# Every fourth state of a Mamba scan: its drive made by GpSimd in SBUF, its decays kept in PSUM

**Profile.** One profiled execution on the slowest core, in us unless ns is written; L12 is line 12 of the kernel. 1 busy time (PEld: TensorE's weight loads), 2 busy tenths in 40 slices (PEclk: granted clock), 3 DMA queues, 4 the chain that ended last, 5 costly groups with the idle time before them and its releaser, 6 DMA issues.

```text
span 1996.9 us, 23771 instructions
## 1 busy us (share of the span) xinstructions
PE 1624.3 (81%) x8720; PEld 722.3 (36%) x8752; DVE 998.5 (50%) x1386; ACT 859.3 (43%) x1371; POOL 303.4 (15%) x136
## 2 busy tenths in 40 slices
PE   5788887787798777867888877867987778899998
PEld 1244442332344422422444423422444324444343
DVE  6833348638624359359333487376243594422221
ACT  5433436245344354254334362363343551444444
POOL 1600004304300006006000034033000060000000
PEclk8999998998999999999999989989999999999999
DMA  6000000000000000000000000000000000000000
GB/s 251 1 6 1 1 1 0 4 2 1 6 0 2 2 0 1 4 1 0 6 1 1 1 0 4 2 1 6 1 1 1 1 0 1 1 0 6 5 0 11
DMA packets 3114, 16.69 MB, mean 8 GB/s; under 512 B 464, under 2 KB 976, under 8 KB 2256
## 3 DMA queue, kind: packets, MB, share of 16 engines
q0 software_dynamic: 576, 8.39, 1.0%
q1 hardware_dynamic: 2416, 6.71, 1.0%
HBM read 14.05 MB, written 1.05 MB: 8 GB/s over the span
## 4 chain that ended last, share of the span: by engine, by line
PE 55%; DVE 23%; POOL 8%; ACT 7%; issue 6%; DMA 0%; another core or an unknown queue 0%; POOLq 0%; DVEq 0%; ACTq 0%; SPq 0%
PE ps L384 11%; PE ps L401 11%; POOL arena L276 8%; DVE arena L907 7%; PE ps L477 5%; DVE ps L901 4%; PE ps L455 4%; PE ps L500 3%; DVE mx L959 3%; PE ps L328 2%; PE ps L481 2%; PE ps L299 2%; PE ps L314 2%; PE ps L287 2%; PE ps L305 1%
## 5 line engine op out<-in xcount | busy, mean ns | idle before, releaser
L328 PE MATMUL ps<-arena,pw 128*128 128x512 f32 x512 | 267.6, 647 | 104.8 <-POOL arena L276 104.8
L276 POOL TENSOR_TENSOR arena<-arena,sq 128x1024 f32<-128x1024 f32 x64 | 150.5, 2352 | 1260.6 <-DVE arena L907 1259.8
L907 DVE TENSOR_TENSOR_SCAN arena<-dA,ps 128x1024 f32<-128x1024 f32 x128 | 292.6, 2286 | 4.4
L384 PE MATMUL ps<-arena,moe_out 128*128 128x512 f32 x512 | 268.4, 606 | 13.7 <-ACT arena L727 13.7
L727 ACT ACTIVATE arena<-ps 128x512 f32<-128x512 f32 x256 | 152.5, 597 | 277.3 <-PE ps L401 277.2
L943 DVE TENSOR_TENSOR arena<-ps,arena 128x512 f32<-128x512 f32 x64 | 44.3, 692 | 333.8 <-ACT arena L719 293.8
L959 DVE TENSOR_REDUCE mx<-ps 128x16 f32<-128x2048 f32 (+1 forms) x64 | 119.5, 1867 | 160.3 <-PE ps L455 160.3
L762 ACT ACTIVATE arena<-ps 128x512 f32<-128x512 f32 (+1 forms) x256 | 136.7, 593 | 143.2 <-PE ps L481 63.6
L709 ACT ACTIVATE dA<-shared,a_neg 128x508 f32<-128x508 f32 x256 | 169.8, 710 | 37.8 <-DVE arena L907 28.9
L328 PEld LDWEIGHTS ps<-arena,pw 128*128 128x128 f32 x512 | 93.0, 200 | 239.0 <-POOL arena L276 169.9
L287 PE MATMUL ps<-ident 128*128 128x512 bf16 x610 | 161.7, 400 | 5.6 <-issue 5.6
(11 more groups left out here) (252 smaller groups left out, 1735.9 us busy)
## 6 DMA issues: line engine op xcount, KB each, us to landing
moe_in<-w_in POOLq DMA_DIRECT2D x2, 2048.0 KB, 12.0
moe_out<-w_out POOLq DMA_DIRECT2D x2, 2048.0 KB, 16.2
pw<-params SPq DMA_DIRECT2D x1, 2169.0 KB, 12.9
x_in<-x_t SPq DMA_DIRECT2D x5, 256.0 KB, 3.1
out<-even_result SPq DMA_DIRECT2D x4, 256.0 KB, 2.3
sel<-selectors SPq DMA_DIRECT2D x1, 768.0 KB, 8.2
pw<-params SPq DMA_DIRECT2D x1, 682.0 KB, 6.0
ctx_in<-ctx_t SPq DMA_DIRECT2D x4, 154.0 KB, 2.2
```

The costliest lines, as they stand in the source:

```text
L276: pool.tensor_tensor(hc[:, n % 2, :, :], hs[:, n % 2, :, :], c_sb[n % 2][:, :].unsqueeze(1).broadcast_to([128, HALF, TOK]), ALU.mult).then ...
L328: mm = pe.matmul(ps[:, 4 + h, :], ident, yacc[:, h, :] if n < 0 else hc[:, n % 2, h, :], start=(n < 0), stop=(n == NS - 1))
L384: mm = pe.matmul(ps[:, 2 + e % 2, :], moe_out[:, l, e, f, :], gelu[:, i % 4, :], start=(f == 0), stop=(f == SLICES - 1))
L907: dve.tensor_tensor_scan(hs[:, n % 2, :, :].rearrange("p h t -> p (h t)"), dA[:, n % 2, :, :, :].rearrange("p h s t -> p (h s t)"), ps[:, ...
```

**Old kernel.**

| | us |
|---|---|
| median of 3 runs | 2000.57 (1999.41 to 2000.97) |
| profiled execution, its own time | 1998.77 |
| profiled execution, its span | 1996.9 |
| busy: TensorE / VectorE / ScalarE / GpSimd | 1624.3 / 998.5 / 859.3 / 303.4 |
| chain that ended last, by engine | TensorE 55%, VectorE 23%, GpSimd 8%, ScalarE 7%, issue 6% |

**Task.**

```python
A = -jnp.exp(A_log)
dt, Bm, Cm = jnp.split(u @ x_proj_w.T, [DT_RANK, DT_RANK + D_STATE], axis=-1)
delta = jax.nn.softplus(dt @ dt_proj_w.T + dt_proj_b)
dA = jnp.exp(delta[..., None] * A)                       # decay
dBu = delta[..., None] * Bm[:, :, None, :] * u[..., None]  # drive
def step(h, inp):
    dA_t, dBu_t, C_t = inp
    h = dA_t * h + dBu_t
    return h, jnp.einsum('bdn,bn->bd', h, C_t)
_, ys = jax.lax.scan(step, h0, (dA, dBu, Cm))            # over the tokens
y = ys + u * D
```

**Change tried.** For states 1, 5, 9 and 13 of each turn the row of B is spread into one PSUM bank only, ScalarE copies it to `b_sb`, and GpSimd multiplies it by `dtu` into `driven` in SBUF, three states ahead of its use (for state 1 at the turn's start). ScalarE writes the decays of these states into the two PSUM banks that held their drive before, with a small activation that writes the zeros at the sequences' first tokens. The scan of these states reads its decays from PSUM and its drive from SBUF. The rows of B for GpSimd and the rows of C share two PSUM banks in turns; the first three are issued before `dtu` is ready, where the rows of C waited for it.

```diff
+        b_sb = sb("b_sb", [128, TOK])
+        driven = sb("driven", [128, HALF, TOK])
+        zeros = sb("zeros", [128, HALF * SEQ])
...
+        POOL_STATES = (1, 5, 9, 13)
+        OWN_STATES = [n for n in range(NS) if n not in POOL_STATES]
+        ROWS = [("b", POOL_STATES[0])]
+        for _n in range(NS):
+            ROWS.append(("c", _n))
+            if _n >= 2 and _n + 2 in POOL_STATES:
+                ROWS.append(("b", _n + 2))
...
 # GpSimd
+                    def drive(s):
+                        pool.wait_ge(S("b_copied"), turn * len(POOL_STATES) + POOL_STATES.index(s) + 1)
+                        pool.tensor_tensor(driven[:, :, :], dtu[:, :, :],
+                                           b_sb[:, :].unsqueeze(1).broadcast_to([128, HALF, TOK]),
+                                           ALU.mult).then_inc(S("driven"), 1)
+
+                    pool.wait_ge(S("dtu"), turn + 1)
+                    drive(POOL_STATES[0])
                     for n in range(NS):
...
+                        if n + 3 in POOL_STATES:
+                            drive(n + 3)
...
 # TensorE
                 def b_row(n):
+                    if n in POOL_STATES:
+                        return
...
+                def row(r):
+                    kind, n = ROWS[r]
+                    if r >= 2:
+                        cs, bs = copied_before(r - 2)
+                        if ROWS[r - 2][0] == "c":
+                            pe.wait_ge(S("c_copied"), turn * NS + cs)
+                        else:
+                            pe.wait_ge(S("b_copied"), turn * len(POOL_STATES) + bs)
+                    pe.matmul(ps[:, C_BANK[r % 2], :], sel[:, n if kind == "b" else NS + n, :], bcs[:, :], start=True,
+                              stop=True).then_inc(S("row"), 1)
...
-                pe.wait_ge(S("dtu"), turn + 1)
-                c_row(0)
-                c_row(1)
+                pe.wait_ge(S("abs_z"), turn + 1)
+                pe.wait_ge(S("one_plus"), turn + 1)
+                row(0)
+                row(1)
+                row(2)
                 for n in range(NS - 1):
                     if n + 2 < NS:
                         b_row(n + 2)
-                        c_row(n + 2)
+                        row(ROWS.index(("c", n + 2)))
+                    if n + 4 in POOL_STATES:
+                        row(ROWS.index(("b", n + 4)))
                     pe.wait_ge(S("hc"), turn * NS + n + 1)
                     add_up(n)
...
 # ScalarE
+                def copy_row(r):
+                    kind, n = ROWS[r]
+                    act.wait_ge(S("row"), turn * len(ROWS) + r + 1)
+                    if kind == "b":
+                        if n > POOL_STATES[0]:
+                            act.wait_ge(S("driven"), turn * len(POOL_STATES) + POOL_STATES.index(n))
+                        act.activation(b_sb[:, :], ps[:, C_BANK[r % 2], :], ACT.Copy).then_inc(S("b_copied"), 1)
+                        return
                     if n >= 2:
                         act.wait_ge(S("hc"), turn * NS + n - 1)
...
+                copy_row(0)
+                act.wait_ge(S("delta"), turn + 1)
                 for n in range(NS):
                     if n >= 2:
                         act.wait_ge(S("scan"), turn * NS + n - 1)
+                    at = DRIVE[n % 2]
+                    if n in POOL_STATES:
+                        act.activation(ps[:, at:at + HALF, :].rearrange("p h (s t) -> p h s t", s=SEQ)[:, :, :, 0],
+                                       zeros[:, :].rearrange("p (h s) -> p h s", h=HALF), ACT.Copy)
                     for m in range(HALF):
-                        ins = act.activation(dA[:, n % 2, m, :, 1:], seqs(dl[:, m, :])[:, :, 1:], ACT.Exp,
+                        to = seqs(ps[:, at + m, :]) if n in POOL_STATES else dA[:, n % 2, m, :, :]
+                        ins = act.activation(to[:, :, 1:], seqs(dl[:, m, :])[:, :, 1:], ACT.Exp,
                                              scale=a_neg[:, l, m, n:n + 1])
                     ins.then_inc(S("decay"), 1)
-                    copy_c(n)
+                    copy_row(ROWS.index(("c", n)))
+                    if n >= 2 and n + 2 in POOL_STATES:
+                        copy_row(ROWS.index(("b", n + 2)))
...
 # VectorE
-                    dve.wait_ge(S("b_row"), turn * NS + n + 1)
-                    dve.tensor_tensor(ps[:, at:at + HALF, :], ps[:, at:at + HALF, :], dtu[:, :, :],
-                                      ALU.mult).then_inc(S("dbu"), 1)
-                    dve.wait_ge(S("dbu"), turn * NS + n + 1)
+                    banks = ps[:, at:at + HALF, :]
+                    if n in POOL_STATES:
+                        decays, drive = banks, driven[:, :, :]
+                        dve.wait_ge(S("driven"), turn * len(POOL_STATES) + POOL_STATES.index(n) + 1)
+                    else:
+                        k = OWN_STATES.index(n)
+                        decays, drive = dA[:, n % 2, :, :, :].rearrange("p h s t -> p h (s t)"), banks
+                        dve.wait_ge(S("b_row"), turn * len(OWN_STATES) + k + 1)
+                        dve.tensor_tensor(drive, drive, dtu[:, :, :], ALU.mult).then_inc(S("dbu"), 1)
+                        dve.wait_ge(S("dbu"), turn * len(OWN_STATES) + k + 1)
...
                     dve.tensor_tensor_scan(hs[:, n % 2, :, :].rearrange("p h t -> p (h t)"),
-                                           dA[:, n % 2, :, :, :].rearrange("p h s t -> p (h s t)"),
-                                           ps[:, at:at + HALF, :].rearrange("p h t -> p (h t)"),
+                                           decays.rearrange("p h t -> p (h t)"),
+                                           drive.rearrange("p h t -> p (h t)"),
                                            0.0, ALU.mult, ALU.add).then_inc(S("scan"), 1)
```

More of the change, by code:

```diff
@@ L211, in decoder_kernel, with copied_before @@
         DRIVE, C_BANK = (0, 2), (6, 7)
+        POOL_STATES = (1, 5, 9, 13)
[5 more added lines that the diff above has]
+                ROWS.append(("b", _n + 2))
+        def copied_before(r):
+            return sum(k == "c" for k, _ in ROWS[:r + 1]), sum(k == "b" for k, _ in ROWS[:r + 1])
         NORMS = 7
@@ L696, in mamba @@
                 act.preload_act_table_set(LOG_EXP)
-                act.wait_ge(S("delta"), turn + 1)
-                def copy_c(n):
-                    act.wait_ge(S("c_row"), turn * NS + n + 1)
+                def copy_row(r):
[6 more added lines that the diff above has]
+                        return
                     if n >= 2:
                         act.wait_ge(S("hc"), turn * NS + n - 1)
-                    act.activation(c_sb[n % 2][:, :], ps[:, C_BANK[n % 2], :], ACT.Copy).then_inc(S("c_copied"), 1)
+                    act.activation(c_sb[n % 2][:, :], ps[:, C_BANK[r % 2], :], ACT.Copy).then_inc(S("c_copied"), 1)
+                copy_row(0)
+                act.wait_ge(S("delta"), turn + 1)
                 for n in range(NS):
@@ L1032, in _ @@
             dve.memset(LN_EPS[:, :], 1e-5)
+            dve.memset(zeros[:, :], 0.0)
             dve.memset(xp[:, :, :, 0:CONV - 1], 0.0)
```

**Effect.** Change in run time: +0.42%.

The changed kernel took 2004.93 us (median of 16 runs, 1997.30 to 2015.21) against 1999.34 us before (median of 16, 1985.52 to 2001.25): ratio 1.0042, 95% interval 1.0023 to 1.0062. It is slower by 0.4%, where 0.6% faster was forecast. The profiled execution took 2010.36 us, its span is 2008.6 us.

A forecast was written before the change was run, and what follows sets the result against it. VectorE was taken to bound the kernel in the eight Mamba turns. Per turn 4.84 - 1.2 - 1.6 - 0.4 = 1.6 us, 13 us in eight turns, from 2000.6 to about 1987.5 us, range 1976 to 1998.

The forecast's parts named there:

- the price of the additions: Behind GpSimd's late product in a turn: an addition takes 1.8 to 2.0 us and VectorE's next drive product waits some 0.2 us.
- Four drive products taken from VectorE in each turn: In the eight turns: VectorE is spared 4.84 us per turn, 38.7 us in all if nothing else set the pace.
- The turn's start: At state 3: the row of B still comes late, so the 1.21 us saved in state 1 becomes a longer wait.
- GpSimd's three operations in series: After the scan of state 6 or 10: GpSimd needs 7.5 us, VectorE only 7.0; about 0.8 us lost each, twice per turn.
- The way to slower that was named: In the turns: GpSimd beside VectorE takes 3.0 instead of 2.35 us, giving about 2029 us; chance of slower 0.06.

**Why the prediction was wrong.**

The prediction said 1987.5 us; the changed kernel took 2004.93 us, against 1999.34 us before.

**The main cause.** The step that failed is the price of the additions (TensorE adding up GpSimd's products in PSUM) behind a late product: the forecast put them at a fixed 1.8 to 2.0 us, the figure of the kernel before, where the granted clock in the middle of a turn was 1.00, and counted some 0.2 us of waiting for VectorE behind each. But the change itself made TensorE idle: GpSimd makes the drive of state 9 or 13 ahead of the product of state 7 or 11, TensorE stood still for 2.4 us until that product came, and behind the idle time its granted clock was 0.50, the lower of its two levels, 1.2 GHz. The additions there took 2.85 and 3.63 us in the first turn, the rows of B, from which VectorE makes its next drives, came behind them, and VectorE waited 1.40 and 1.76 us for these rows. The first of the two places cost VectorE over a microsecond in all eight turns, the second in three of the eight. With nothing else changed than ten additions of zero (matmuls with weights of zero, added to the same sum) put into that idle time on TensorE, the clock stayed at 1.00, the eight turns went from 499.1 to 482.9 us, and the time was 0.9936 of the kernel before (0.9916 to 0.9957): 1985.95 us. The forecast gain of 13 us and the measured loss of 6.0 us in the turns lie 19 us apart, and the clock's fall is 16.2 of them. The Trainium skill, TensorE: Matmul & The Clock Gate, section "What's actually happening", says that the throttled state is the default and that activity releases it, with two levels; the granted clock of this trace agrees, with 1.00 and 0.50 and no value between in its records.

**The rest of the sum, term by term.**

- Four drive products taken from VectorE in each turn, 38.7 us: right; its busy time on them fell by 38.3 us.
- The turn's start, where 1.2 us were to be lost because state 3's row of B waits for an addition at the low clock: right. That wait alone, as the run with the additions of zero shows it, was 11.1 us against 2.3 before the change, or 1.1 us in a turn.
- GpSimd's three operations in series (a product, a drive, the next product), which were to hold VectorE for 1.6 us a turn: right in kind, too high. With the clock kept up the eight turns took 482.9 us; with the drives of states 5, 9 and 13 left out, where the clock stayed up as well, they took 474.5 us. That is 1.05 us a turn, of which 0.2 us are state 3's wait.
The near match of 1985.95 us with the forecast 1987.5, once the clock was kept up, is therefore partly luck. The turns alone gained 10.2 us and not 13, and two terms were off in opposite directions: the series on GpSimd cost less than forecast, the distance between product and scan more.

**The way to slower that was named.** The forecast held that GpSimd might take 3.0 instead of 2.35 us when it works back to back beside VectorE. It did not: 2.353 and 2.352 us for products and drives. The Trainium skill, GPSIMD Engine Reference, section "8. Key points", names contention with VectorE instructions that have two SBUF inputs; the scans here, before and after, read one operand from SBUF and one from PSUM, so no run here shows that. The slower outcome came through TensorE, whose own work the change hardly touched.

**What is left open.** Outside the turns, code that is the same in all these kernels took 1498.5 to 1511.4 us in the six profiled executions, 1503.8 before and 1509.5 after. The clock's low stretches lie at other places there from trace to trace. Whether the change moves them in a regular way is not shown, and each figure for the turns comes from one profiled execution. Why the clock fell at the second place in some turns and not in others is open too.

**What to carry to other kernels.**

Before an addition or a row that TensorE makes is priced at its duration in the old trace, look what the change does to the idle time in front of it: work put ahead of a hand-over on another engine can cost TensorE its clock, and then everything behind it. The test is cheap: additions of zero into a sum that is open anyway fill the wait without changing the result; here ten of them, at each of two places in a turn, turned 0.4% slower into 0.6% faster. And when a change gives semaphores that one engine waits for different counts per turn, look for sequencer instructions between its dependent operations.

**What had not been expected of the hardware.**

The granted clock fell to 0.50 behind an idle time of only 2.4 us, while TensorE was 81% busy over the span. It does not do so each time: in the changed kernel the addition was slow behind 11 of 16 such idle times. In the run that only moved VectorE's wait for its own product behind its other waits, the first turn's addition of state 7 took 3.67 us and that of state 11 took 1.98 us, although the same 2.41 us of idle time stood in front of each. TensorE's timeline of that run:

```profile
71.22 3.67 PE L356 MATMUL ps<-arena,pw 128*128 128x512 f32 x4 [2.41 <-POOL arena L302]
...
86.25 1.98 PE L356 MATMUL ps<-arena,pw 128*128 128x512 f32 x4 [2.41 <-POOL arena L302]
```

Matmuls with weights of zero, ten in such an idle time, kept the clock at 1.00 at all 16 places.
